# A fused transformer layer on one core: a tree's sum and ReLU moved to DVE, PE transposes, ACT blocks and loads re-ordered

### What is the reference?

```python
# cross attention: 16 heads of 64, context of 2048 rows; softmax over the keys
x = x + xattn(layernorm(x), ctx, ctx, w_q, w_k, w_v, w_o)
x = x + attn(layernorm(x), W_Q, W_K, W_V, W_G, W_O, gn_weight, gn_bias)
x = x + ffn(layernorm(x), ...)

def _fff(x, nw, nb, w1, b1, w2, b2, act):            # one tree
    node = 0
    for _ in range(8):
        logit = einsum('bsd,bsd->bs', x, nw[node]) + nb[node]
        node = 2 * node + 1 + (logit > 0)
    leaf = node - 255
    h = act(einsum('bsd,bsdl->bsl', x, w1[leaf]) + b1[leaf])     # 16 hidden values
    return einsum('bsl,bsld->bsd', h, w2[leaf]) + b2[leaf]

def ffn(x):
    xn = (x - mean) / sqrt(sd + 1e-5)
    q, k, v = (_fff(xn, ..., relu) for each of three trees)
    y = xn + softmax(q @ k.T / sqrt(128)) @ v
    return y + _fff(y, ..., gelu)
```

### What was edited?

- The sum over the first tree's up products (batches 0 to 2) moves on DVE from place 0 of its slot (ahead of the maxima) to place 1 (behind them), and DVE takes its ReLU right behind it; POOL took it before. The semaphore counts follow.
- On PE, the transposes of q and k (qk_t) and of the attention's weights (attp_t) go from behind the contexts to ahead of them in the same slot; the transpose of xf goes from ahead of the ring item to behind it (batches 0 to 2).
- For the third tree (v) of batches 0 and 1, ACT weighs 4 of 16 blocks, POOL 12; before it was 8 and 8.
- ACT gets an exponential of one value behind the GELU of batches 0 and 1 at the end of the slot.
- Before the loop, DVE takes every second lower part of the first batch's transposed context; POOL did all four. The first batch's context rows are loaded ahead of the small tables, and POOL waits for the tables in slot 4 and no longer ahead of the loop.

```diff
@@ -45,13 +45,13 @@
 
 
 
-PE_AT = dict(of="PE", xn1_t=42, qk=43, vg=44, score0=45, score1=46, yv=47, gated_t=50, wo=51, xf_t=53,
-             logits=54, logits_v=56, paths=55, path_v=57, qk_t=67, att=67.5, attp_t=69, attv=71, y_t=72, logits_f=73,
+PE_AT = dict(of="PE", xn1_t=42, qk=43, vg=44, score0=45, score1=46, yv=47, gated_t=50, wo=51, xf_t=53.5,
+             logits=54, logits_v=56, paths=55, path_v=57, qk_t=66, att=67.5, attp_t=68, attv=71, y_t=72, logits_f=73,
              path_f=73.5)
 ACT_AT = dict(of="ACT", xn1_t=43, vg=45, square=48, gated_t=51, xf_t=54, down0=62, down1=64, down2=68, qk_t=67,
-              att=68, attp_t=69, y_t=72, gelu=82, down3=84)
+              att=68, attp_t=69, y_t=72, gelu=82, load_exp=83, down3=84)
 DVE_AT = dict(of="DVE", x1=41, xn1=42, rope=44, silu=45, decay0=46, decay1=47, norm=49, x2=52, xf=53, turns=55, turns_v=57, pick=56,
-              pick_v=58, hid0=60, hid1=62, hid2=67, out0=65, out1=66, attmax=68, y=72, turns_f=73,
+              pick_v=58, hid0=61, hid1=62, hid2=67, out0=65, out1=66, attmax=68, y=72, turns_f=73,
               pick_f=74, hid3=81)
 POOL_AT = dict(of="Pool", root1=41, rope=44, mask_q=44, gain=47, gate=49, root2=52, gather_up01=56, gather_up2=58,
                gather_down01=56, up0=59, up1=60, relu0=61, weigh0=61, up2=65, relu1=62, gather_down2=63, weigh1=62,
@@ -86,6 +86,7 @@
     ("Pool", "out2"): 1000,
 }
 LAST_AT = {
+    ("ACT", "load_exp"): 1000, ("PE", "xf_t"): 53,
     ("DVE", "gate"): 51, ("Pool", "mask_q"): 1000,
     ("PE", "vg"): 43, ("DVE", "silu"): 48, ("PE", "logits_v"): 54, ("PE", "path_v"): 55, ("DVE", "turns_v"): 55, ("DVE", "pick_v"): 56,
     ("Pool", "gather_up2"): 57, ("Pool", "gather_down01"): 56, ("Pool", "gather_down2"): 57,
@@ -139,7 +140,9 @@
 
     if b == B - 1:
         return ((0, 10, 0), (7, 10, 0), (7, 10, 0), (8, 8, 4))[t]
-    return (0, LW, 0) if (b, t) == (B - 2, 3) else (LW, LW // 2, 0)
+    if (b, t) == (B - 2, 3):
+        return 0, LW, 0
+    return LW, LW // 4 if t == 2 and b < B - 2 else LW // 2, 0
 
 
 def query_pair(slot):
@@ -288,6 +291,7 @@
             return leaf[(2, 3, 1, 1 if b == B - 1 else 3)[t]][:]
 
         hid = sb("hid", [P, 4, LW])
+        spare = sb("spare", [P, B])
         tree = sb("tree", [P, 4, D])
         att_nm, att_sum, att_r = sb("att_nm", [P, 1]), sb("att_sum", [P, 1]), sb("att_r", [P, 1])
 
@@ -328,7 +332,7 @@
 
         names = """
             ld_x ld_x_rest ld_ident ld_wqk ld_wqk_next warm_ready ld_st0 ld_st1 ld_st2 ld_st3 ld_wv ld_wo ld_rest got_up0 got_up1 got_up2
-            got_up3 got_down0 got_down1 got_down2 got_down3 ct_hi_ready c_hi_ready stored
+            got_up3 got_down0 got_down1 got_down2 got_down3 ct_hi_ready c_hi_ready ct_split_dve stored
             var_ready rstd_ready eg_plus gate_ready xn_ready xnt_done xnt_ready ld_wqk_rest wqk_done wqk_ready
             q0_done q0_ready ct_split c_split s_done negmax_ready exp_done ring_filled ring_free
             ring_taken block_ready own_ready third_blocks third_sum sum_done v_copied ap_scaled v_weighed v_summed roped root_ready gain_ready scaled group_root ysq_ready wv_centred qmask_last hi_done av_done av_taken dve_link pool_link wv_turned wvt_ready wvo_done wvo_ready xn1_ready xn1t_done
@@ -341,6 +345,12 @@
         S = {n: sem(n) for n in names}
         block = es.enter_context(nc.Block())
 
+        def keys_split(b, c):
+
+            if b == 0:
+                return S["ct_split_dve" if c % 2 else "ct_split"], c // 2 + 1
+            return S["ct_split"], CH * b + c + 1 - CH // 2
+
         def part(pair, kt):
 
             return (0, kt) if kt < KT // 2 else (1 + pair % 2, kt - KT // 2)
@@ -353,7 +363,9 @@
 
             if t == 3:
                 return S["gelu_done"], b + 1
-            return (S["h_last"], t + 1) if b == B - 1 else (S["h_ready"], 3 * b + t + 1)
+            if b == B - 1:
+                return S["h_last"], t + 1
+            return (S["relu_done"], 2 * b + t) if t else (S["h_ready"], b + 1)
 
         def by_tree(b, t):
 
@@ -401,7 +413,7 @@
 
             def load_c(i):
                 b, c = i // CH, i % CH
-                sp.wait_ge(S["ct_split"], i + 1)
+                sp.wait_ge(*keys_split(b, c))
                 rows = ctx_rows[b, 512 * c:512 * (c + 1), :]
                 sp.dma_start(by_key_tile(stage[:, c, :]), rows.rearrange("(k p) d -> p k d", p=P))\
                     .then_inc(S[f"ld_st{c}"], 16)
@@ -415,6 +427,8 @@
             sp.dma_start(x_sb[:, 1:B, :], x.rearrange("b p d -> p b d")[:, 1:B, :]).then_inc(S["ld_x_rest"], 16)
             sp.dma_start(wq_rows[:, 4:H, :], by_head(wq_t)[:, 4:H, :]).then_inc(S["ld_wqk_rest"], 16)
             sp.dma_start(wk_rows[:, 4:H, :], by_head(wk_t)[:, 4:H, :]).then_inc(S["ld_wqk_rest"], 16)
+            for c in range(CH):
+                load_c(c)
             sp.dma_start(wsm[:], w_small).then_inc(S["ld_rest"], 16)
             sp.dma_start(xp[:], xpos).then_inc(S["ld_rest"], 16)
             sp.dma_start(dec[:], decay).then_inc(S["ld_rest"], 16)
@@ -423,8 +437,6 @@
             sp.dma_start(nw[:, :, 0:NODES], node_w).then_inc(S["ld_rest"], 16)
             sp.dma_start(nb_rows[:, 0:NODES], node_b).then_inc(S["ld_rest"], 16)
             sp.dma_start(lid[:], leaf_ids.partition_broadcast(P)).then_inc(S["ld_rest"], 16)
-            for c in range(CH):
-                load_c(c)
             for b in range(B):
                 if b + 1 < B:
                     for c in range(CH):
@@ -684,7 +696,7 @@
 
                 b, h = n // H, n % H
                 if h == 0:
-                    pe.wait_ge(S["ct_split"], CH * b + c + 1)
+                    pe.wait_ge(*keys_split(b, c))
                 if n == 0 and c == 0:
                     pe.wait_ge(S["q0_ready"], 1)
                 elif n % 2 == 0 and c == 0:
@@ -894,7 +906,7 @@
                     act.wait_ge(S["stored"], 16 * b)
                     nc.scalar.copy(done, ps_m[:, 2 * P:3 * P]).then_inc(S["out_ready"], 1)
                 elif k == "load_exp":
-                    nc.scalar.activation(att_r[:], half[:, 0, 0:1], ACT.Exp)
+                    nc.scalar.activation(spare[:, b:b + 1], half[:, 0, 0:1], ACT.Exp)
                 elif k == "load_gelu":
                     nc.scalar.activation(gsq[:, 0:1], half[:, 0, 0:1], ACT.Gelu)
                 elif k == "out_copy":
@@ -948,7 +960,7 @@
                         nc.scalar.copy(ys[b], y_ps).then_inc(S["y_ready"], 1)
                 elif k == "gelu":
                     if b < B - 1:
-                        act.wait_ge(S["hid_ready"], 4 * b + 4)
+                        act.wait_ge(S["hid_ready"], 3 * b + 3)
                     else:
                         act.wait_ge(S["ff_pre"], 1)
                     nc.scalar.activation(hid[:, 3, :], hid[:, 3, :], ACT.Gelu).then_inc(S["gelu_done"], 1)
@@ -1074,7 +1086,7 @@
                 for g in range(CH):
                     for k, b in steps_at(ACT_AT, s, 0):
                         if k[:4] == "down" and s < HEADS and g in (1, 2):
-                            down_part(b, int(k[4]), 2 * (g == 2), LW // 2 if g == 2 else 2)
+                            down_part(b, int(k[4]), 2 * (g == 2), shares(b, int(k[4]))[1] if g == 2 else 2)
                     if 2 <= s < HEADS:
                         upper_pt(s - 2, g)
                     if g == 1:
@@ -1188,7 +1200,11 @@
                 if b < B - 1:
                     dve.wait_ge(S["up_ready"], 4 * b + t + 1)
                     w = w[:, :, 0:D // 2] if halved(b, t) else w
-                    nc.vector.reduce_sum(hid[:, t, :], w, axis=AXX).then_inc(S["hid_ready"], 1)
+                    if t:
+                        nc.vector.reduce_sum(hid[:, t, :], w, axis=AXX).then_inc(S["hid_ready"], 1)
+                        return
+                    link(nc.vector.reduce_sum(hid[:, t, :], w, axis=AXX))
+                    nc.vector.tensor_scalar_max(hid[:, t, :], hid[:, t, :], 0.0).then_inc(S["h_ready"], 1)
                     return
                 first_product(t)
                 link(nc.vector.reduce_sum(hid_ps[:, t, n:LW], w[:, n:LW, :], axis=AXX))
@@ -1340,6 +1356,10 @@
             nc.vector.tensor_copy(xn_t[:, 0, :], ps_m[:, 0:P]).then_inc(S["xnt_ready"], 1)
             dve.wait_ge(S["hi_done"], 1)
             tt(q_lo[:, 0, :], ps_m[:, 2 * P:4 * P], q_hi[:, 0, :].bitcast(F32), ALU.subtract).then_inc(S["q0_ready"], 1)
+            for c in range(1, CH, 2):
+                dve.wait_ge(S["ct_hi_ready"], c + 1)
+                o = slice(512 * c, 512 * (c + 1))
+                tt(ct_lo[:, o], stage[:, c, :], ct_hi[:, o].bitcast(F32), ALU.subtract).then_inc(S["ct_split_dve"], 1)
             his[0] = 1
 
             def lower(n, g):
@@ -1515,8 +1535,8 @@
                     weigh.then_inc(S["up_ready"], 1)
 
             def relu(b, t):
-                pool.wait_ge(S["hid_ready"], 4 * b + t + 1)
-                nc.gpsimd.tensor_scalar_max(hid[:, t, :], hid[:, t, :], 0.0).then_inc(S["h_ready"], 1)
```

(11 more changed lines are left out.)

### What did one profiled run look like?

One profiled execution on the slowest core, in us unless ns is written; L12 is line 12 of the kernel. 1 busy time (PEld: TensorE's weight loads), 2 busy tenths in 40 slices (PEclk: granted clock), 3 DMA queues, 4 the chain that ended last, 5 costly groups with the idle time before them and its releaser, 6 DMA issues.

```text
span 660.1 us, 10956 instructions
## 1 busy us (share of the span) xinstructions
PE 613.4 (93%) x4217; PEld 535.1 (81%) x4217; DVE 452.8 (69%) x802; ACT 392.9 (60%) x838; POOL 265.0 (40%) x256
## 2 busy tenths in 40 slices
PE   7899999999999999898999999898999999888297
PEld 3688888999998989777898989787989898775286
DVE  2666656778766777677777776786777777765663
ACT  3765556576655655677654855768555854831163
POOL 3210001031111105895343247986252347854532
PEclk9999999999999999999999999999999999998599
DMA  9710000020100006140030028030030017012923
GB/s 203 227 33 1 1 0 1 1 65 20 46 1 1 1 1 249 81 132 0 1 134 1 1 69 328 18 117 0 2 132 1 2 41 292 8 62 93 346 91 140
DMA packets 21402, 48.54 MB, mean 74 GB/s; under 512 B 1508, under 2 KB 14696, under 8 KB 17256
## 3 DMA queue, kind: packets, MB, share of 16 engines
q0 software_dynamic: 4608, 34.74, 14.1%
q1 hardware_dynamic: 16168, 12.85, 7.1%
q10 hardware_dynamic: 576, 0.26, 0.1%
HBM read 47.59 MB, written 0.26 MB: 72 GB/s over the span
## 4 chain that ended last, share of the span: by engine, by line
PE 64%; POOL 13%; DVE 11%; ACT 6%; DMA 3%; issue 2%; POOLq 0%; DVEq 0%; ACTq 0%
PE ps_s L443 21%; PE ps_av L443 20%; PE ps_ring L708 13%; PE ps_ring L443 5%; PE ps_m L443 4%; POOL leaf L1507 4%; ACT prob L1046 3%; DVE chunk_max L1358 2%; DVE pt_lo L1131 2%; POOL leaf L1511 2%; POOL ct_lo L1476 2%; DMA leaf<-up_v_dram,idx 2%; ACT pt_hi L977 2%; DVE hid L1191 1%; DMA leaf<-down_f_dram,idx 1%
## 5 line engine op out<-in xcount | busy, mean ns | idle before, releaser
L977 ACT CAST pt_hi<-ps_ring 128x512 fp32r<-128x512 f32 x256 | 144.4, 590 | 147.5 <-PE ps_ring L708 147.2
L1131 DVE TENSOR_TENSOR pt_lo<-ps_ring,pt_hi 128x512 fp32r<-128x512 f32 x256 | 170.1, 686 | 64.3 <-ACT pt_hi L977 64.2
L1046 ACT ACTIVATE prob<-ps_s,neg_max 128x1024 f32<-128x1024 f32 x128 | 141.6, 1113 | 27.3 <-DVE neg_max L1441 27.1
L708 PE MATMUL ps_ring<-ident,prob 128*128 128x128 f32 x1024 | 145.0, 274 | 12.3 <-DVE q_lo L1131 4.9
L1358 DVE TENSOR_REDUCE chunk_max<-ps_s 128x1 f32<-128x1024 f32 x128 | 150.5, 1214 | 3.9 <-PE ps_s L443 3.7
L443 PE MATMUL ps_av<-pt_hi,c_hi 128*128 128x256 f32 x512 | 151.3, 295 | 0.0
L708 PEld LDWEIGHTS ps_ring<-ident,prob 128*128 128x128 f32 x1024 | 116.9, 140 | 39.5 <-issue 19.1
L443 PE MATMUL ps_av<-pt_lo,c_hi 128*128 128x256 f32 x512 | 144.7, 283 | 0.0
L443 PE MATMUL ps_av<-pt_hi,c_lo 128*128 128x256 f32 x512 | 144.7, 283 | 0.0
L443 PE MATMUL ps_s<-ct_hi,q_hi 128*128 128x512 f32 x256 | 112.0, 438 | 4.5 <-ACT prob L1046 2.3
L443 PE MATMUL ps_s<-ct_hi,q_lo 128*128 128x512 f32 x256 | 101.1, 395 | 0.0
(11 more groups left out here) (279 smaller groups left out, 748.1 us busy)
## 6 DMA issues: line engine op xcount, KB each, us to landing
stage<-ctx_t_dram SPq DMA_DIRECT2D x16, 256.0 KB, 3.0
stage<-ctx_rows_dram SPq DMA_DIRECT2D x16, 256.0 KB, 3.0
leaf<-w_v_dram SPq DMA_DIRECT2D x1, 512.0 KB, 7.6
leaf<-w_o_dram SPq DMA_DIRECT2D x1, 512.0 KB, 9.6
dec<-decay_dram SPq DMA_DIRECT2D x1, 512.0 KB
nw<-node_w_dram SPq DMA_DIRECT2D x1, 510.0 KB
wsm<-w_small_dram SPq DMA_DIRECT2D x1, 448.0 KB
leaf<-wq_t_dram SPq DMA_DIRECT2D x1, 384.0 KB, 11.1
```

The lines of the kernel that those rows point to most:

```text
L708: last = nc.tensor.transpose(o[:, i * P:(i + 1) * P], prob[:, n % 2, k:k + P], ident[:])
L977: nc.scalar.copy(pt_hi[:, pp, row:row + KPC, P * (n % 2):P * (n % 2 + 1)], ps_ring[:, i % 2, :].rearrange("p (k q) -> p k q", k=KPC)).then ...
L1046: nc.scalar.activation(prob[:, n % 2, 1024 * e:1024 * (e + 1)], ps_s[:, 1024 * e:1024 * (e + 1)], ACT.Exp, bias=neg_max[:, n:n + 1], accum ...
L1131: return nc.vector.tensor_tensor(o, a, b_, op)
```

### What were the times without the change?

| what | value |
| --- | --- |
| time, median of 3 runs | 664.2 us (663.47 to 666.05) |
| profiled execution: its own time, its span | 661.91 us, 660.1 us |
| busy, share of the span: PE, PEld, DVE, ACT, POOL | 93%, 81%, 69%, 60%, 40% |
| granted PE clock, mean | 0.987 |
| chain that ended last: PE, POOL, DVE, ACT, DMA, issue | 64%, 13%, 11%, 6%, 3%, 2% |
| DMA | 48.54 MB, mean 74 GB/s |

### What was expected?

PE, busy 93% of the span, was taken as the bound, with gains only at the start and where trees let it run dry. Start 1.5, two batches 6 and third batch 1 us sum to 8.5 off 664.2: 656 us, range 651 to 662.

### Faster or slower?

The kernel now needs 1.5% less time.

| | before | after |
| --- | --- | --- |
| time, median of 4 runs each | 664.77 us (663.47 to 666.05) | 654.42 us (653.38 to 654.56) |
| ratio | | 0.9853, 95% interval 0.9835 to 0.9870 |
| profiled execution: time, span | 661.91, 660.1 us | 653.38, 651.6 us |
| busy, share of the span: PE, DVE, ACT, POOL | 93%, 69%, 60%, 40% | 94%, 70%, 60%, 41% |

The 664.2 us above is the median of the first three of these runs before. The kernel is 10.35 us faster by the medians, 8.5 us in the two profiled executions; the one of before lies 2.9 us under its median, the one of after 1.0 us.

What follows compares the result with a forecast made beforehand.

Steps and rivals of the forecast that it cites:

- Release of DVE: First-tree slots, batches 0 and 1: sum behind the maxima releases DVE up to 2.6 us, 1.5 us kept.
- Third batch: Batch after the first two: about 1 us gained from the moved sum and the transpose of xf.
- Blocks and earlier transposes: Batches 0 and 1: ACT loses four blocks, 1.6 us; transposes take most of its 2.5 us wait, worth perhaps 0.5 us.
- Start: Before head 0: DVE takes two of POOL's four context splits, last ready about 2 us earlier, 1.5 us kept.
- Counted as 0: The added exponential on ACT and the changed order of the loads: no gain or loss expected.
- PE standing still for the q and k transposes: PE waits ahead of contexts for DVE's second leaf sum, loses more than ACT gains: 668 us; slower by over 0.5%, 0.07.

### Why the prediction came out right, and which steps did not hold

The main cause of the faster kernel is a pair of moves in the first tree: its up sum on DVE goes behind the maxima, and its ReLU goes from POOL to DVE. Before, the maxima of one head a batch waited while DVE idled 1.42 us for POOL and summed for 1.22 us. With both moves put back the kernel took 658.73 us instead of 654.42, and 4.8 us of the 7.5 us that the heads from 3 to 63 gain were gone. The forecast was 656 us in a range of 651 to 662; 654.42 us was measured.

Here a head's lead is how much earlier the instruction that ends its maxima starts than in the kernel before. The trees of the first three batches run beside heads 27 to 42, 43 to 58 and from 59 on. For the three batches the forecast was 3, 3 and 1 us, and the leads grew by 2.6, 2.7 and 2.2 us: that the total comes so close is in part luck, as the errors cancel.

**Release of DVE, 1.5 us a batch kept of 2.6 us.** The size was right: heads 30 and 46 came 2.64 us earlier, and 1.41 and 1.42 us of it stayed, because POOL's own chain moved only by that much. The reason was half wrong. The prediction named POOL's chain as the limit, but expected it to take the rest back in DVE's wait for POOL's fold two slots later. That wait did not change (1.36 and 1.35 us). The rest went earlier: 0.7 us at the next head, where DVE now waits for POOL's second up sum, and 0.55 us at the head after it, head 32, whose scores on PE wait for POOL's split of the next batch's context. The last of these scores starts 3.23 us earlier than before, and head 32's lead is 3.22 us; PE's lines before and then after:

```profile
285.72 0.50 PE L443 MATMUL ps_s<-ct_hi,q_hi 128*128 128x512 f32 x1 [0.28 <-POOL ct_lo L1476]
```

```profile
282.49 0.50 PE L455 MATMUL ps_s<-ct_hi,q_hi 128*128 128x512 f32 x1 [0.28 <-POOL ct_lo L1496]
```

And the prediction took the ReLU for a small item on POOL's chain (it lasts 0.27 us there). With the ReLU alone put back on POOL the sum's move was worth nothing: head 31 lost 2.67 us of the 2.65 us that head 30 had gained, since ACT, which weighs the first tree's rows in slot 31, then waited 2.9 us for POOL's ReLU instead of 0.5 us. POOL's timeline shows why: the ReLU stood behind POOL's second product and its halving, 4.6 and 2.4 us. The chain of waits of the kernel before went through this link already, from POOL's ReLU to ACT's product, and the prediction did not read it.

**Place and engine need each other the other way too.** With the ReLU on DVE and both sum and ReLU ahead of the maxima the kernel took 671.57 us, slower than before, mainly because DVE's ReLU was held for 3.28 us by POOL's running product, and as much again in each of the two batches behind. Behind the maxima it is held as well, 1.22 us, but there it costs nothing: DVE then waits 0.33 us more for POOL's second up sum in any case, and the ReLU ends at 270.39 us, where ACT is free for its product at 270.42 us. The prediction gave DVE's ReLU no price; that its place made it free was luck. ACT's product in the changed kernel:

```profile
270.42 0.69 ACT L975 ACTIVATE leaf<-leaf,hid 128x128 f32<-128x128 f32 x2
```

**Third batch, about 1 us.** Too small: 2.2 us. Of the 2.64 us that head 62 gained, head 63 kept 1.99 us, as no further batch's context has to be split by POOL behind it. Only the wait for POOL's second up product takes 0.65 us back.

**Blocks and earlier transposes, added up.** The forecast was some 3 us a batch in all, so that 1.0 us is left for ACT's four blocks beside 1.5 us from DVE and 0.5 us from the transposes. The two together measured 1.1 us a batch, and the terms don't add up. Alone the four blocks brought 0.2 us and the earlier transpose of the weights 0.02 us. With this transpose alone put back behind the contexts (655.43 us) ACT's saved time became a wait of 1.69 us for PE. With eight blocks on ACT again (656.74 us) head 35 gained 0.61 us and head 36 gave 0.59 us back in a wait of PE for POOL's split of the context rows. With both, head 35 gains 1.76 us and the same wait, 0.62 us, takes back 0.64 us: the split of the rows, which the prediction did not count, bounds both. The earlier transposes of q and k, which removed a wait of 2.5 us from ACT, moved no head where they stand (33 and 34, 49 and 50) by more than 0.02 us; they were not run alone.

**Start, 1.5 us.** Of this size in the profiled executions, 1.3 us: from the first scores to the first maximum it took 6.1 us with all four splits on POOL and 4.8 us with two of them on DVE. But in other kernels with DVE's splits that stretch took 5.2 to 6.5 us, as a context chunk landed late, and the medians with and without it (655.28 and 654.42 us) are not apart.

**Counted as 0.** The added exponential moves a table load of 1.28 us ahead, and heads 41, 42, 57 and 58 gained nothing (-0.09 to 0.00 us). Between heads 0 and 3 the lead grows by 0.2 to 0.3 us in every profile with the new order of the loads. The later transpose of xf, which the prediction counted into the third batch's 1 us, stands where the lead steps by 0.1 to 0.2 us a batch (near heads 27, 43 and 59). None of the three was run alone, so these causes are argued and not shown.

**PE standing still for the q and k transposes** until DVE's second leaf sum is out, the forecast's way to a slower kernel of 668 us, did not come: heads 33 and 34 keep their lead to 0.02 us.

Behind head 63 the two profiled executions lose 0.75 us of the lead. It first rises to 9.9 us and then falls by 1.45 us at DVE's wait for PE's scores of the last batch's attention; most of that is PE's lower granted clock there, told below. What stays open is the 1.8 us between the medians (10.35 us) and the two profiled executions (8.5 us); the runs of the kernel before alone lie 2.6 us apart (663.47 to 666.05 us).

### What carries over to other kernels?

Before an instruction is moved off an engine that waits, look for the second reader of its result: here ACT needed the ReLU of the same sum, and moving the sum without it only moved the wait from DVE to ACT, 2.65 us out and 2.67 us back. Two waits in one slot that end together have to be removed together; here each alone was worth 0.02 and 0.2 us a batch, and both 1.1 us, which is what the next wait left. Comparing the start of one instruction per loop turn between two traces shows such steps to about 0.1 us, where the medians of the whole kernel, with intervals of about 1 us or more either side, did not.

### What did the runs show of the hardware?

A DVE tensor_scalar of 128x16 fp32 (the moved ReLU) from and to SBUF was held until POOL's running product ended. It took 1.22, 1.18 and 1.18 us in the three batches of the changed kernel, 3.28 to 3.30 us with the sum and the ReLU ahead of the maxima, where it started earlier in that product, and it ended within 0.05 us of the product's end each time; the like instruction of the last batch, with PSUM as its source, took 0.17 us at 613.04 us, inside a POOL product that ran from 611.69 to 613.77 us. The DVE sums and subtractions with one SBUF input ran beside POOL at their usual lengths (1.21 and 0.69 us). The Trainium skill, "SBUF — State Buffer", section "SBUF: two separate sides", says that VectorE in a two-port mode and GpSimd hold a shared pair of ports as an exclusive lock for a whole instruction; the trace agrees in the end of the hold (270.39 us beside POOL's 270.35 us); that the held ReLU ran in such a mode no run shows. The instruction that was not held, DVE's line and then POOL's:

```profile
613.04 0.17 DVE L1216 TENSOR_SCALAR hid<-ps_ring 128x16 f32<-128x16 f32 x1
```

```profile
611.69 2.08 POOL L1527 TENSOR_TENSOR leaf<-leaf,xf 128x896 f32<-128x896 f32 x1 [1.98 <-DMA leaf<-up_k_dram,idx]
```

PE's granted clock in the last batch: PE waits 11.8 us for the gathered rows in both kernels, and its clock falls from 2.4 to 1.2 GHz (granted 0.50). With the work back it is at 0.50 from 616 to 620 us after the change and already at a mean of 0.82 in the like stretch of before, and the first 34 matmuls take 6.93 us and 5.76 us. That is 1.2 us of difference between two executions in code that the change doesn't touch, and it makes up most of what the changed kernel's lead loses at DVE's next wait for PE, 2.13 us and not 0.69 us. With the sum and the ReLU ahead of the maxima, PE stood still for 4.6 to 4.7 us behind the held ReLU in each of three batches, and its granted clock fell to 0.50 there too. The windows of the last batch by stretch, before and then after (us, busy us and count of PE, PEld, DVE, ACT, POOL, granted clock, DMA share, GB/s):

```profile
626.00:630.00 4.00, 4.00 (x32) 4.00 (x31) 1.78 (x4) 3.64 (x14) 1.97 (x2) 0.82 1.01 422
```

```profile
616.00:620.00 4.00, 4.00 (x21) 4.00 (x20) 1.79 (x4) 3.90 (x14) 1.86 (x2) 0.50 1.00 421
```

DVE's wait for PE's scores, before and then after:

```profile
634.45 0.29 DVE L1302 TENSOR_REDUCE att_nm<-ps_s 128x1 f32<-128x128 f32 x1 [0.69 <-PE ps_s L443]
```

```profile
626.01 0.29 DVE L1318 TENSOR_REDUCE att_nm<-ps_s 128x1 f32<-128x128 f32 x1 [2.13 <-PE ps_s L455]
```
